# Row statistics, the front, routing and attention masks of a four-part graph network, re-ordered at once

**Profile.** The page is one execution under the profiler, slowest core; times in us unless marked ns, Lnnn a source line. Parts: engine busy times, 40 slices in busy tenths (PEclk is TensorE's granted clock), DMA queues, the critical chain, the costliest instruction groups (busy, mean ns, idle before and its releaser), DMA issues. The chain is left out here.

```text
span 1756.2 us, 24843 instructions
## 1 busy us (share of the span) xinstructions
PE 1447.9 (82%) x8546; PEld 1131.3 (64%) x8547; DVE 1039.3 (59%) x1866; ACT 517.7 (29%) x1225; POOL 220.0 (13%) x328
## 2 busy tenths in 40 slices
PE   4899988995668639906888869999959999999997
PEld 2577776853643226506787755555538898898887
DVE  5788885276521167999999975421164453254254
ACT  2588870000211023104555551300022231122122
POOL 0222220401110000000000005000018102201200
PEclk9999998998569969958999989999979999999999
DMA  6000001033639742401121010100011101000011
GB/s 150 0 0 0 0 3 43 1 99 112 202 125 389 296 122 64 97 14 29 30 58 30 29 59 20 29 1 0 0 46 53 30 1 37 22 16 16 22 45 45
DMA packets 77519, 102.48 MB, mean 58 GB/s; under 512 B 33042, under 2 KB 57743, under 8 KB 76311
## 3 DMA queue, kind: packets, MB, share of 16 engines
q1 hardware_dynamic: 75386, 93.13, 17.8%
q0 software_dynamic: 1280, 6.29, 1.0%
q10 hardware_dynamic: 770, 1.92, 0.4%
HBM read 90.33 MB, written 11.01 MB: 58 GB/s over the span
## 5 line engine op out<-in xcount | busy, mean ns | idle before, releaser
L1399 PE MATMUL ps<-B,gat_room 125*125 125x97 f32 x1600 | 195.7, 278 | 84.3 <-DVE gat_room L1359 84.3
L1399 PEld LDWEIGHTS ps<-B,gat_room 125*125 125x125 f32 x1600 | 182.9, 191 | 97.5 <-DVE gat_room L1359 95.1
L479 PE MATMUL ps<-gat_room,g_A 125*128 125x250 bf16 x1600 | 181.7, 271 | 20.9 <-ACT g_A L520 20.8
L479 PEld LDWEIGHTS ps<-gat_room,g_A 125*128 125x128 bf16 x1600 | 152.4, 98 | 44.9 <-ACT g_A L520 29.2
L1163 DVE CUSTOM_DVE_ANT_0 g_junk<-g_srow,MN 125x1250 bf16<-125x1250 f32 x90 | 137.4, 1527 | 6.2 <-DMA g_srow<-ald 3.4
L520 ACT ACTIVATE g_A<-g_A,g_act_edges 125x128 bf16<-125x128 bf16 x400 | 127.7, 390 | 39.6 <-DVE g_A L408 39.5
L1354 ACT ACTIVATE gat_room<-gat_room,g_scol 125x1250 f32<-125x1250 f32 x80 | 106.9, 1338 | 103.2 <-DVE gat_room L1348 103.2
L1348 DVE SCALAR_TENSOR_TENSOR gat_room<-g_ab,g_scol 125x1250 f32<-125x1250 f32 x80 | 120.6, 1508 | 2.3 <-PE ps L1399 1.8
L1359 DVE SCALAR_TENSOR_TENSOR gat_room<-gat_room,CT 125x1250 f32<-125x1250 f32 x80 | 116.2, 1452 | 1.4 <-ACT gat_room L1354 1.3
L1741 POOL CAST a_wh<-a_raw 128x768 fp32r<-128x768 f32 x24 | 20.5, 854 | 481.0 <-PE ps L1771 245.8
L1341 PE MATMUL ps<-gat_room,A 128*125 128x384 f32 x240 | 79.4, 494 | 0.0
(11 more groups left out here) (348 smaller groups left out, 2903.3 us busy)
## 6 DMA issues: line engine op xcount, KB each, us to landing
expert_w<-in_L_ffn_wo_dram SPq DMA_DIRECT2D x14, 1152.0 KB, 14.2
expert_w<-in_L_ffn_wi_dram SPq DMA_DIRECT2D x10, 1152.0 KB, 13.1
g_ab<-abd SPq DMA_DIRECT2D x9, 1093.8 KB
gat_room<-in_L_ffn_wi_dram SPq DMA_DIRECT2D x6, 1152.0 KB, 15.7
g_srow<-ald SPq DMA_DIRECT2D x9, 546.9 KB
c_fold_w<-in_L_gnn_W_dram SPq DMA_DIRECT2D x12, 384.0 KB, 4.4
gat_room<-in_L_gnn_W_dram SPq DMA_DIRECT2D x4, 1152.0 KB, 6.7
a_raw<-in_L_ffn_Wqk_dram SPq DMA_DIRECT2D x12, 384.0 KB, 3.5
```

The costliest lines, as they stand in the source:

```text
L479: last = nc.tensor.matmul(sums[:, off:off + T * WIN], A[:, h, i, g, :], G[:, h, g, :], start=False, stop=True, skip_group_check=True)
L1399: last = nc.tensor.matmul(ps[:NT, bank, at:at + C + 1], P[:, i % PR, t * NT:(t + 1) * NT], hx[:, s, h, :], start=(s == 0 and t % GO == 0), ...
```

**Timings so far.**

| | us |
|---|---|
| median of 3 runs (1759.73 to 1765.84) | 1762.29 |
| profiled execution | 1757.44 |
| its span in the trace | 1756.2 |
| busy: PE / PEld / DVE / ACT / POOL | 1447.9 / 1131.3 / 1039.3 / 517.7 / 220.0 |

**Computes.**

```
x = x + L0_gnn(layernorm(x))   # low-rank relu(x Wd + bd) Wu + bu + x, then two graph convolutions
x = x + L0_ffn(layernorm(x))   # rms-normed rows, router, 16 experts of capacity 64
x = x + L1_gnn(layernorm(x))   # graph attention, 8 heads of 96, elu, then 1 head of 768
x = x + L1_ffn(layernorm(x))   # gated mix of 3 causal attention heads
```

**Patch.**

1. `row_statistics` takes `bn_stats` of half a tile into a shared tile `bn` right behind the sum that completes it: in gcn one addition later, in experts and in the wide attention both halves behind each tile. `norm_and_turn` and the routing take these (`early`) and begin with `bn_aggr`.
2. ln0: edges and the small weights with `W1` are loaded ahead of `X`; the edges' keys, limits and transposes and the low-rank product move from dense_graph into ln0's block; its turning has three PSUM banks (5 to 7). In dense_graph the three low-rank products are interleaved, each on its own 32 columns of the array.
3. `route_norm` and `route` become `norm_and_route`: PE turns the normalized tiles before the rms scale, the router matrix is multiplied by `ln_w` instead, logits come as 16 x 500 matmuls, are turned back and scaled by the rms there; the sum of squares is computed from mean and variance; `X + XN` is made on ACT as `X * xa + xb` behind the softmax's exponential.
4. gat_project: all ten clipped tiles have a place, masks come in order of destination tiles 0 to 3, 4 to 7, 8 to 9, DVE evicts 5 of the first 10 groups, and the maxima of head 0 start behind each third.

```diff
+def row_statistics(nc, early, src, t, h):
+    half = D // 2
+    nc.vector.bn_stats(early["bn"][:, t, h, :], src[:, t, h * half:(h + 1) * half]).then_inc(early["done"], 1)
@@ norm_and_turn
+            if early:
+                means(parts[0])
+                means(parts[1])
+                norm(0)
+                norm(1)
+            if "vector" in beside:
+                beside["vector"](dve)
...
-                act.wait_ge(stats_done, (3 * T // 2, 3 * T)[i])
+                act.wait_ge(stats_done, (1 if early else 3) * part.stop)
@@ program, ln0
                         def load(sp):
+                            load_edges(sp, ins, low)
+                            load_graph_weights(sp, ins, low)
                             for i in range(T // 2):
...
+                        norm_and_turn(nc, "ln0", ..., beside={..., "vector_first": lambda dve: edge_rows(nc, dve, low, tab),
+                                              "vector": lambda dve: edge_limits(nc, dve, tab, ps),
+                                              "tensor_first": turn_first, "tensor": lambda pe: edge_marks(nc, pe, tab, ident, ps), ...
+                                      banks=(5, 6, 7))
@@ dense_graph
+            for k in range(K):
+                for g, (n0, nn) in enumerate(CHUNKS):
+                    last = nc.tensor.matmul(ps[32 * g:32 * g + R, 5 + g, 0:nn], low["wd"][:, k, :], XT[:, k, n0:n0 + nn],
@@ gcn
+                    if i:
+                        dve.wait_ge(y_out, i)
+                        row_statistics(nc, early, X, (i - 1) // 2, (i - 1) % 2)
@@ norm_and_route
         def _(sp):
+            sp.dma_start(wr[:], ...).then_inc(loaded, 16)
+            sp.dma_start(lnwc[:], ins["L0_ffn_ln_w"].rearrange("(k p) -> p k", p=128), ...).then_inc(loaded, 16)
+            for j in range(SLOTS):
+                load_pair(sp, ins, ring, j)
...
+            deviations(0)
+            turned_out(0)
+            turned_out(1)
+            deviations(1)
+            for t in range(2, T):
+                turned_out(t)
...
+            for t in range(T):
+                act.wait_ge(normed, t + 1)
+                nc.scalar.activation(X[:, t, :], X[:, t, :], ACT.Identity, bias=xb[:, t:t + 1], scale=xa[:, t:t + 1]).then_inc(added, 1)
...
+            for t in range(5):
+                turn(t)
+            pe.wait_ge(wrl_done, 1)
+            logits(0)
+            for t in range(5, 9):
+                turn(t)
+            logits(1)
+            turn(9)
+            logits(2)
...
+            means(parts[0])
+            means(parts[1])
+            norm(0)
+            row_scales(0)
+            dve.wait_ge(loaded, 64)
+            nc.vector.tensor_tensor(wrl[:], wr[:], lnwc[:].unsqueeze(2).broadcast_to([128, K, E_MOE]), ALU.mult).then_inc(wrl_done, 1)
+            norm(1)
+            row_scales(1)
+            root(0)
+            for t in range(5):
+                scale(t)
+            root(1)
+            scale(5)
...
+            for t in range(6, T):
+                scale(t)
@@ experts
+                dve.wait_ge(comb, t + 1)
+                for h in range(2):
+                    row_statistics(nc, early, X, t, h)
@@ gat_project
-        groups = [(s, q, n) for s in range(T) for q, n in QS]
+        groups = [(s, q, n) for q, n in QS for s in range(T)]
+        def on_dve(i):
+            s, q, n = groups[i]
+            return q == 0 and s % 2 == 1
...
+                    if first and h == 0 and t in (0, 4, 8):
+                        mask_copied(dve, t // 4 * T + 9)
+                        mask_copied(dve, t // 4 * T + 8)
                     row_maximum(nc, dve, rows, MN, h, t)
+                if h == 0:
+                    dve.wait_ge(al_sb, 1)
...
@@ gat_attention_wide
+                dve.wait_ge(o_out, 2 * t + 2)
+                for h in range(2):
+                    row_statistics(nc, early, X, t, h)
```

More of the change, by code:

```diff
@@ L541, in _, with gcn @@
             copy_out(NWIN - 1, 6)
-def gcn(nc, ins, low, XT, MT, X, W, stat, ones, ps, g):
+def gcn(nc, ins, low, XT, MT, X, W, stat, ones, ps, g, early):
     H = H_GCN
@@ L862, in _ @@
+            for t in range(5):
[7 more added lines that the diff above has]
+            logits(2)
+            for q in range(3):
+                last = logits_back(q)
             last.then_inc(lg_done, 1)
@@ new lines, in row_scales @@
+            def row_scales(i):
+                part = parts[i]
+                mean, var, rstd = (stat[:, part, j] for j in range(3))
+                nc.vector.tensor_tensor(msq[:, part], var, rstd, ALU.mult).then_inc(rstd_done, 1)
+                nc.vector.scalar_tensor_tensor(xb[:, part], mean, -1.0, rstd, ALU.mult, ALU.mult)
+                dve.wait_ge(rstd_done, 3 * i + 2)
+                nc.vector.tensor_tensor(msq[:, part], msq[:, part], rstd, ALU.mult).then_inc(msq_done, 1)
+                nc.vector.tensor_scalar(xa[:, part], rstd, 1.0, None, ALU.add).then_inc(rstd_done, 1)
```

591 lines of the change are left out of this document (297 added, 294 removed).

**Forecast.** It took the kernel as barrier-separated stages, each its own sum, routing largest with one engine at a time. 3.0 + 29.7 + 2.4 + 5.4 + 7.6 = 48.1 off 1757.44 gives 1709.3; with the median 4.85 higher, 1714 us, range 1700 to 1741.

**Effect.** The kernel now needs 2.6% less time.

The changed kernel takes 1712.64 us (median of four runs, 1708.24 to 1720.21) against 1761.01 (1750.18 to 1765.84): ratio 0.9738, 95% interval 0.9676 to 0.98. Run once more beside other kernels it took 1712.03, ratio 0.9745 (0.9708 to 0.9782). Forecast were 1714 us and a range of 1700 to 1741.

A forecast was written before the change was run, and what follows sets the result against it.

The forecast's parts named there:

- any change in the stages not named: Sign that would show the prediction wrong: stages without a term, such as expert attention, change; forecast gain there 0.
- Routing: gcn and routing block: logits ready at +35.0 instead of +68.3; 33.3 - 2.7 - 0.9 = 29.7 us saved.
- the wait for the loads: Routing: DVE, then ACT and PE, wait for the transposed `ln_w`, landing at +8.3; a wait of 3.3 us.
- The scales ahead of the ranks: Routing, DVE: four scales behind the logits, 0.98 each, cover only PE's wait of 1.21; 2.7 us lost.
- Cover for ACT's additions and the stores: Routing's end: both lie beside 11.3 us of DVE and PE work; without that cover up to 8 us return.
- Rival (a): TensorE stays at half clock through the routing (13.2) and ln2 (3.3): 31.6 us saved, 1731; chance 0.20.
- (b): Small loads are late, at the start (6.1) and in the router's wait (7.2): 34.8 us saved, 1727; chance 0.09.
- (c): Kernel slower than before, through routing's wait for `loaded`; a load behind all eight matrices costs 22, leaves 26; chance 0.03.
- Start: ln0 and dense graph: first window at 55.3 instead of 58.30; 3.0 us saved, ends 7 and -3.
- Experts and ln2: Additions lose 6.1 us as the DMA's cover is too short, ln2 saves 8.5; 2.4 saved, ends -1 and 4.
- Maxima: Row maxima: first maximum earlier, set by score row 0 landing about 665.2; 5.4 us saved, ends 3.5 and 6.6.
- ln3: Statistics covered in wide attention but 0.9 at the end; rest terms to +17.4 instead of +26.2; 7.6 us saved.

The follow-up runs named there:

- lnwc_late: Changed kernel with the load of the transposed ln_w issued behind the eight expert matrices instead of ahead of them; 1738.52 us.
- four_orders: Changed kernel with four reorderings: ACT's routing copies, ACT's bias steps, DVE's scales 6 to 9 before the logits wait, first score row loaded alone; 1697.2 us.
- per_tile: Changed kernel with logits taken as before the change, per tile six matmuls of 16 columns; 1720.69 us.
- rt_behind: Changed kernel with ACT's three low-rank bias steps moved behind its part of the first window; 1704.57 us.
- four_and_ahead4: `four_orders` with only the statistics of tiles 0 to 3 taken between the experts' additions, the others in ln2; 1697.56 us.
- act_order: Changed kernel with ACT's routing order changed: both variance roots, then copies of tiles 0 to 4, then the two scale roots; 1704.88 us.
- run 24: Not a run label: a verb and a count in "PE had run 24 transposes in 2.79 us", told of `pe_busy`.
- pe_busy: Changed kernel with five unused matmuls of 500 columns put on PE at the start of the routing; 1713.96 us.
- pool_adds: Changed kernel with six additions of 768 columns on an unread tile put on POOL at the start of the routing; 1720.06 us.

**Why the prediction was right.**

**Total.** 48.1 us were forecast, 48.4 lie between the medians. It is a sum of stages separated by barriers, and the terms hold stage by stage: 46.8 in the stages that it names in the first profile, 52.8 in the second. The sign "any change in the stages not named" did show: those two stages lost 9.7 and 8.1 us, most of it in the last one, with the clock. That loss had no term: the forecast was made against one execution, and named only the 4.85 by which the median differs. That the totals agree to 0.3 us is therefore in part luck; what the profiles bear out is the sum to within some 5 us, and its mechanisms.

**Routing, 29.7 forecast, 32.2 measured (with gcn's 0.95).** Each step came somewhat early: part 0 normalized at +4.1 (forecast 4.4), the loads at +6.5 (8.3), the last small statistics at +10.2 (12.4), first logits +12.5 to +19.4 (14.4 to 22.2), second to +27.5 (30.1), third to +31.7 (34.3), ready +32.9 (35.0). The term that was mis-sized is the wait for the loads: 2.02 us instead of 3.3, the load landing about 3.5 behind its issue, between the two figures that the prediction weighed. The lower one, near 2 us, is given by the Trainium skill, DMA: Bandwidth & Descriptors (Anatomy of one DMA), for transfers that GpSimd issues; this load is issued by SP. That the wait is passed on one to one is shown (`lnwc_late`), which makes it the largest part of the 2.1 by which the logits came early. The scales ahead of the ranks, 2.7 forecast, are 2.3 (17.7 from logits to DVE's last step, against 15.4). gcn's beat stayed 1.29. Cover for ACT's additions and the stores held as forecast, but the cover of the stores was about to end: once DVE was 2.6 earlier, they set the block's end (`four_orders`). The undone parts, each by itself: statistics 8.5 to 8.9, form of the product 8.4 to 8.8, POOL's additions 6.5 to 6.9. The remaining 9 or so of the 33 us (scales out of the way of the turning, the halves, the clock) were not taken apart.

**Rival (a).** Half the clock throughout did not come: 0.74 over the first logits, 1.00 from 442 on. But its ground, PE busy at 0.50 before the change, was sound: with the old product it returns whole (`per_tile`). What decided was the form of the product, as the forecast had it, and for the first twelve records the idle time ahead of them. **Rivals (b) and (c)** rest on the one wait. It was short, and (c)'s claim that even a load behind all eight matrices would cost 22 and leave 26 is nearly what was measured: 25 in the routing, 20 left in all.

**Start, 3.0 forecast, 0.3 in the profile, 3.3 in the second one.** ACT's first window work came at 56.5 and at 54.6 (55.3). The size is right, and the path was drawn rightly (products, bias steps, registers). Two things make the 2.7 us that the first profile lacks. The load of `X` ended later: its second half was normalized at 36.4, where the forecast had 34.5 and the second profile has 33.4 (the six others with this start have 33.2 to 34.7). And the step that was missing is what PE's idling does to the first window: of the 1.78 by which PE's first window began earlier in the first profile, 0.8 went at once, since its 32 products took 6.03 us (granted clock 0.58), 5.26 before the change and 3.58 at the full clock (`rt_behind`); another 0.7 is spread over the other 49 windows. This loss is not the same each time; in the second profile the 32 products took 4.90. The path that was drawn could be cut by 7 us and more.

**Experts and ln2, 2.4 forecast, 1.2 and 1.8.** Additions 5.8 longer (6.1 forecast), ln2 8.3 shorter (8.5). Gathers to the first addition vary from 107.9 to 110.1 over the profiles, which is more than the rest of the miss. That the cover of the DMA is too short was right; that taking fewer statistics there would be better, which one could conclude, did not come true in the one split that was tried (`four_and_ahead4`).

**Maxima, 5.4 forecast, 5.3.** The first maximum stands at +13.7 (13.6), and the row of scores is what is late. (The prediction's own figures add up to 665.4 for its landing, not 665.2.) **ln3, 7.6 forecast, 7.8:** 9.1 in ln3, 1.3 back in the wide attention, where 0.9 was expected.

**What to carry to other kernels.**

Undo the parts of a change one by one before crediting its title: the early statistics were 19 of 48 us, and the product's form and POOL's additions together some 15. Where a stage runs one engine at a time, read the order on the engine that only passes data on (ACT's roots ahead of its copies, its bias steps ahead of its windows): two such orders cost 7 us each, and a short gap on PE there is paid twice, as time and as clock. And after each gain ask what ends the block now: four orders that should give 20 gave 15; some 3 of the missing us are there because stores behind 9.4 MB of prefetched weights had become the routing's end, the rest because the first maximum did not move.

**What the hardware showed that was not expected.**

- PE was granted half the clock while the profile has it busy 27.00 of 27.00 us, with pieces of 16 and 125 columns (`per_tile`), and the full clock with 500-column products in the same place (`act_order`).
- PE had run 24 transposes in 2.79 us at the full clock; behind one gap of 4.00 us the next twelve records of products took 6.91 instead of 5.2 us (`pe_busy`).
- With additions running on POOL, two of DVE's four instructions on five elements took 1.43 and 1.45 us instead of 0.16 (`pool_adds`).
